# Splitting the softmax step of an attention loop and gathering four small matmuls of an expert loop

### What is the reference?

```python
# heavy attention: 8 heads, head width 64, one null key and value in front
sim = jnp.einsum('bhid,bhjd->bhij', q, k) * dh ** (-0.5)
attn = jax.nn.softmax(sim, axis=-1)
out = jnp.einsum('bhij,bhjd->bhid', attn, v)
...
# experts: E = 8, HID = 2048, R = 16 (low-rank terms)
def _lora_out(g, W, b, A, B):
    base = jnp.einsum('teh,edh->ted', g, W)
    low = jnp.einsum('ter,edr->ted', jnp.einsum('teh,erh->ter', g, A), B)
    return base + low + b
...
h1 = _lora_in(xf, W1, b1, A1, B1)
h3 = _lora_in(xf, W3, b3, A3, B3)
g = jax.nn.silu(h1) * h3
y_e = _lora_out(g, W2, b2, A2, B2)
y = jnp.einsum('te,ted->td', gates, y_e)
```

### What was edited?

In the attention loop the score matmuls are issued as two pieces that signal separately. The one maximum over 2049 columns becomes four over 512 columns, a copy of the last column and a maximum over the five results. The exponential becomes two instructions of 1024 and 1025 columns, and the first eight transposes wait for the first alone. The second copy of transposed weights moves from ScalarE to VectorE. In the expert loop the four A2 matmuls are issued together, after the last of the four hidden blocks, with the same operands and accumulation.

```diff
-        P.do("tensor", sim_mm(),
-             waits=[(S["ex"], B["ex"] + it), (S["vec"], VD0), (S["sgn"], SGN0)],
+        P.do("tensor", simp(0, 2),
+             waits=[(S["ex"], B["ex"] + max(0, 2 * it - 1)), (S["vec"], VD0),
+                    (S["sgn"], SGN0)],
              inc=S["sim"])
+        P.do("tensor", simp(2, 4, withnull=True),
+             waits=[(S["ex"], B["ex"] + 2 * it)], inc=S["sim"])
+        for kc in range(4):
+            P.do("vector", (lambda kc=kc: lambda E:
+                            E.reduce_max(smwk[:, 2 + kc:3 + kc],
+                                         pSIM[:, 512 * kc:512 * kc + 512],
+                                         axis=AX.X))(),
+                 waits=[(S["sim"], B["sim"] + 2 * it + (1 if kc < 2 else 2)),
+                        (S["ex"], B["ex"] + max(0, 2 * (it - 1)))],
+                 drain=True)
+        P.do("vector", lambda E: E.tensor_copy(smwk[:, 6:7], pSIM[:, 2048:2049]),
+             drain=True)
         P.do("vector", (lambda sl=it % 2: lambda E:
-                        E.reduce_max(smwk[:, sl:sl + 1], pSIM[:, 0:2049], axis=AX.X,
+                        E.reduce_max(smwk[:, sl:sl + 1], smwk[:, 2:7], axis=AX.X,
                                      negate=True))(),
...
         P.do("scalar", (lambda sl=it % 2: lambda E:
-                        E.activation(attnbf[:, 0:2049], pSIM[:, 0:2049], AF.Exp,
+                        E.activation(attnbf[:, 0:1024], pSIM[:, 0:1024], AF.Exp,
                                      bias=smwk[:, sl:sl + 1], scale=1.0))(),
              waits=[(S["mx"], B["mx"] + it + 1), (S["tp"], B["tp"] + 3 * it)],
+             inc=S["ex"], drain=True)
+        P.do("scalar", (lambda sl=it % 2: lambda E:
+                        E.activation(attnbf[:, 1024:2049], pSIM[:, 1024:2049], AF.Exp,
+                                     bias=smwk[:, sl:sl + 1], scale=1.0))(),
              inc=S["ex"], drain=True)
...
-        P.do("tensor", tpb(0), waits=[(S["ex"], B["ex"] + it + 1),
+        P.do("tensor", tpb(0), waits=[(S["ex"], B["ex"] + 2 * it + 1),
                                       (S["tes"], B["tes"] + 2 * it)],
...
-        P.do("scalar", lambda E: E.copy(attnT[:, 1024:2048], pT[:, 0:1024]),
+        P.do("vector", lambda E: E.tensor_copy(attnT[:, 1024:2048], pT[:, 0:1024]),
              waits=[(S["tp"], B["tp"] + 3 * it + 2)], inc=S["tes"], drain=True)
...
-                P.do("tensor", (lambda hc=hc, par=par: lambda E:
-                                E.matmul(pMISC[32:48, 0:512],
-                                         a2tqb[par][:, 16 * hc:16 * hc + 16],
-                                         gTq[:, 512 * hc:512 * hc + 512],
-                                         start=(hc == 0), stop=(hc == 3)))(),
-                     waits=[(S["vec"], S["vec"].n)], inc=S["mm2"])
+            def u2mm(par=par):
+                def f(E):
+                    ins = None
+                    for hc in range(4):
+                        ins = E.matmul(pMISC[32:48, 0:512],
+                                       a2tqb[par][:, 16 * hc:16 * hc + 16],
+                                       gTq[:, 512 * hc:512 * hc + 512],
+                                       start=(hc == 0), stop=(hc == 3))
+                    return ins
+                return f
+            P.do("tensor", u2mm(), waits=[(S["vec"], S["vec"].n)], inc=S["mm2"])
```

More of the change, by code:

```diff
@@ L920, in build, with simp @@
         qsl = hq[64 * hr:64 * hr + 64, 2048 * hp + 128 * qc:2048 * hp + 128 * qc + 128]
-        def sim_mm(qsl=qsl, hp=hp, hr=hr):
+        def simp(k0, k1, qsl=qsl, hp=hp, hr=hr, withnull=False):
             def f(E):
[L924 to L932, removed]
-            return f
@@ L934, in build @@
-        P.do("tensor", sim_mm(),
-             waits=[(S["ex"], B["ex"] + it), (S["vec"], VD0), (S["sgn"], SGN0)],
+                ins = None
+                for kc in range(k0, k1):
+                    ins = E.matmul(pSIM[:, 512 * kc:512 * kc + 512], qsl,
+                                   hk[64 * hr:64 * hr + 64,
+                                      2064 * hp + 512 * kc:2064 * hp + 512 * kc + 512],
+                                   start=True, stop=True)
+                if withnull:
+                    ins = E.matmul(pSIM[:, 2048:2049], qsl,
+                                   hk[64 * hr:64 * hr + 64,
+                                      2064 * hp + 2048:2064 * hp + 2049],
+                                   start=True, stop=True)
@@ L937, in build @@
+        P.do("vector", lambda E: E.tensor_copy(smwk[:, 6:7], pSIM[:, 2048:2049]),
+             drain=True)
         P.do("vector", (lambda sl=it % 2: lambda E:
-                        E.reduce_max(smwk[:, sl:sl + 1], pSIM[:, 0:2049], axis=AX.X,
+                        E.reduce_max(smwk[:, sl:sl + 1], smwk[:, 2:7], axis=AX.X,
                                      negate=True))(),
-             waits=[(S["sim"], B["sim"] + it + 1), (S["ex"], B["ex"] + max(0, it - 1))],
              inc=S["mx"], drain=True)
@@ L959, in build @@
              waits=[(S["tp"], B["tp"] + 3 * it + 1)], inc=S["tes"], drain=True)
-        P.do("tensor", tpb(8), waits=[(S["tes"], B["tes"] + 2 * it + 1)],
+        P.do("tensor", tpb(8), waits=[(S["ex"], B["ex"] + 2 * it + 2),
+                                      (S["tes"], B["tes"] + 2 * it + 1)],
              inc=S["tp"])
```

### Where does the old version spend its time?

The page is one execution under the profiler, slowest core; times in us unless marked ns, Lnnn a source line. Parts: engine busy times, 40 slices in busy tenths (PEclk is TensorE's granted clock), DMA queues, the critical chain, the costliest instruction groups (busy, mean ns, idle before and its releaser), DMA issues.

```text
span 9917.4 us, 69556 instructions; the slowest of 8 cores (9870.4 to 9917.4 us)
## 1 busy us (share of the span) xinstructions
PE 5628.9 (57%) x22208; PEld 2117.3 (21%) x22208; DVE 3106.3 (31%) x5168; ACT 1472.6 (15%) x1691; POOL 305.0 (3%) x335
## 2 busy tenths in 40 slices
PE   5400222444444445337777777777777777777776
PEld 1100000122222222012222222222222222222222
DVE  3635444722222222332222222222222222222222
ACT  1020001022222221011111111111111111111111
POOL 0031000000000000000000000000000000000000
PEclk7655555755555556679889999999898899999998
DMA  2200000100000001021011010110201011010100
GB/s 79 47 0 0 0 0 17 30 1 0 0 1 0 0 0 43 0 27 26 13 14 26 13 26 14 20 20 13 27 13 26 14 16 23 14 26 13 27 13 34
DMA packets 149525, 169.10 MB, mean 17 GB/s; under 512 B 55972, under 2 KB 125092, under 8 KB 142772
## 3 DMA queue, kind: packets, MB, share of 16 engines
q0 software_dynamic: 140512, 111.61, 8.1%
q1 hardware_dynamic: 8660, 53.04, 1.5%
HBM read 267.67 MB, written 8.39 MB: 28 GB/s over the span
## 4 chain that ended last, share of the span: by engine, by line
PE 40%; DVE 8%; issue 4%; ACT 4%; DVEq 1%; DMA 0%; POOL 0%; ACTq 0%; PEldq 0%; POOLq 0%
PE pSIM L1318 20%; PE pSIM L1380 11%; ACT gtmp L1341 4%; PE pSIM L1323 3%; DVE gtmp L1346 2%; DVE gTq L1352 2%; PE pMISC L1356 2%; DVE x L1404 2%; PE pMISC L1279 1%; PE pSIM L1386 1%; DVE u2sb L1362 1%; DVEq L155 1%; DMA b3ce<-b3c 0%; PE pSIM L1301 0%; DVE u1sb L1292 0%
## 5 line engine op out<-in xcount | busy, mean ns | idle before, releaser
L1380 PE MATMUL pSIM<-gTq,w2b 128*128 128x512 bf16 x4096 | 1209.4, 443 | 187.5 <-DVE u2sb L1362 107.2
L1346 DVE TENSOR_TENSOR gtmp<-gtmp,gtmp 128x512 bf16<-128x512 bf16 x512 | 217.7, 425 | 3018.2 <-ACT gtmp L1341 3018.2
L1318 PE MATMUL pSIM<-xl2T,w1b 128*128 128x512 bf16 x4096 | 1114.9, 421 | 21.5 <-DVE u3sb L1297 21.5
L1318 PE MATMUL pSIM<-xl2T,w3b 128*128 128x512 bf16 x4096 | 983.1, 383 | 0.0
L1333 ACT ACTIVATE gtmp<-pSIM,b1ce 128x512 bf16<-128x512 f32 x512 | 351.8, 687 | 4095.8 <-PE pSIM L1323 4095.8
L1404 DVE SCALAR_TENSOR_TENSOR x<-pSIM,x 128x512 f32<-128x512 f32 x1024 | 708.1, 691 | 769.1 <-PE pSIM L1380 455.8
L1356 PE MATMUL pMISC<-gTq,a2tqb 128*16 128x512 bf16 x512 | 200.6, 392 | 1115.7 <-DVE gTq L1352 1115.7
L951 PE MATMUL pT<-idbf,attnbf 128*128 128x128 bf16 x2048 | 258.8, 305 | 800.7 <-ACT attnbf L943 633.3
L1380 PEld LDWEIGHTS pSIM<-gTq,w2b 128*128 128x128 bf16 x4096 | 390.0, 108 | 915.6 <-issue 724.1
L1318 PEld LDWEIGHTS pSIM<-xl2T,w1b 128*128 128x128 bf16 x4096 | 388.2, 105 | 602.7 <-issue 302.7
L1318 PEld LDWEIGHTS pSIM<-xl2T,w3b 128*128 128x128 bf16 x4096 | 360.8, 98 | 497.1 <-issue 141.1
(11 more groups left out here) (258 smaller groups left out, 4697.0 us busy)
## 6 DMA issues: line engine op xcount, KB each, us to landing
w1b<-w1q POOLq DMA_DIRECT2D x32, 1024.0 KB, 9.6
w3b<-w3q POOLq DMA_DIRECT2D x32, 1024.0 KB, 15.6
w2b<-w2q POOLq DMA_DIRECT2D x32, 1024.0 KB, 19.2
xs<-xT SPq DMA_DIRECT2D x24, 1024.0 KB, 4.9
xc<-xT SPq DMA_DIRECT2D x16, 1024.0 KB, 4.9
out<-x SPq DMA_DIRECT2D x8, 1024.0 KB, 10.2
wst<-wqkv POOLq DMA_DIRECT2D x8, 256.0 KB, 4.2
cos<-cos SPq DMA_DIRECT2D x1, 1024.0 KB
```

What stands on the lines that cost most here:

```text
L1318: E.matmul(pSIM[:, 512 * bank:512 * bank + 512], wb[:, 512 * dc + 128 * hc:512 * dc + 128 * hc + 128], xl2T[:, 2048 * dc + 512 * tc: 2048 ...
L1346: P.do("vector", lambda E: E.tensor_mul(gtmp1[:, :], gtmp1[:, :], gtmp2[:, :]), waits=[(S["scl"], S["scl"].n), (S["scl2"], S["scl2"].n), ( ...
L1380: ins = E.matmul(pch(yb), w2b[par][:, 1024 * hc + 128 * dc: 1024 * hc + 128 * dc + 128], gTq[:, 512 * hc:512 * hc + 512], start=(hc == 0), ...
```

### How long did it take before?

| | |
|---|---|
| time before, median of 2 runs (lowest to highest) | 9942.55 us (9923.91 to 9961.19) |
| the profiled execution's own time | 9918.97 us |
| its span, slowest core | 9917.4 us |
| spans of the 8 cores | 9870.4 to 9917.4 us |
| TensorE matmul busy | 5628.9 us (57%) |
| VectorE busy | 3106.3 us (31%) |
| ScalarE busy | 1472.6 us (15%) |
| heavy attention, first to last exponential | 1992 to 3821 us of the span |
| experts | from about 4150 us to the end |

### What did the forecast say?

TensorE, with its in-order queue, was taken to set the time in the experts, and a chain of steps in attention. Savings of 837 + 99 + 50 + 25 = about 1010 us gave 8930 us, range 8770 to 9110 us.

### Did it help?

Faster: a run takes 10.7% less time than it did.

The changed kernel took 8924.32 us (median of 11 runs) beside 9977.1 us for the kernel before (10 runs): ratio 0.8935, 95% interval 0.8895 to 0.8974. The forecast of 8930 us, range 8770 to 9110 us, held. In some executions of a kernel, before and after the change, the four cores of one die show a lower granted clock than the others and the time is some per cent longer: the medians in this document count all executions, the ratios and their intervals only the others.

What follows compares the result with a forecast made beforehand.

Steps and rivals of the forecast that it cites:

- 837 us for the freed waits: Experts: 384 of the 512 TensorE waits before the A2 matmuls go, saving 837 us, with no new wait expected.
- 99 us from the clock of the h1 groups: Experts, h1 groups after the A2 wait: three quarters of their 132 us excess over h3 goes, saving 99 us.
- 50 us less in the output groups, from the clock: Experts, output groups after the last wait, which stays: they also lose time to the clock; 50 us counted as saved.
- 25 us for attention: Attention loop: a net 0.2 us gained in each of 128 iterations, 25 us, with first transposes some 0.85 us sooner.
- The split of the maximum: Attention: pieces take about 3.4 us against 2.29 us, begun about 1 us earlier; nothing to 0.4 us lost.
- The way to the other side: Experts granted only the half level: 2300 us more against 860 us saved, about 11,400 us; slower by over 2%, chance 0.01.

### Why was the prediction right, and where its terms were off?

**The main cause.** The kernel went from 9977.1 to 8924.32 us because TensorE no longer waits between the hidden blocks of the experts; attention adds about one part in ten. Its queue is in order, and the small A2 matmul of each block waited for two activations and two multiplications, with the next block's large matmuls, which needed none of them, behind it; the forecast was built on this. Before, 512 such waits cost 1115.7 us; after, 128 cost 271.0 us. With the A2 matmuls gathered but an empty instruction waiting at the old places, 877.9 us of idle time came back and the kernel took 9883.77 us, ratio 0.9913 to the kernel before, where the changed kernel has 0.8935. Gathering A2 alone, with attention as before, gave 0.8994.

**837 us for the freed waits: right.** The idle time fell by 844.7 us. No new wait took its place: in the timeline of the changed kernel the h1 and h3 groups follow each other every 2.15 us at full clock, and ScalarE and VectorE finish their part of a block within the next one.

**99 us from the clock of the h1 groups: right, a little too small.** The forecast was that the clock falls in the waits, so that some h1 groups start at the half level, and that three quarters of the excess of h1 over h3, 132 us, would go. The h1 groups fell by 110.4 us, to 1004.5 us beside 994.1 for h3, so nearly the whole excess went, and rose to 1103.5 us when the waits were put back. Both groups hold some 20 us that came from the stretches in which this core was granted 0.81: with the maximum in one instruction again, a run without such stretches, they took 982.9 and 974.0 us.

**50 us less in the output groups, from the clock: wrong, and of the wrong sign.** They rose from 1209.4 to 1293.9 us. The step that failed was to expect that fewer falls in the blocks would also spare the groups behind the last wait. That wait stayed, followed by a second one for `u2sb` or `u2bf`, and in one pass of the trace the granted clock went from 1.00 to 0.64 there. With eight discarded matmuls in the last wait the output groups took 1022.6 us and the kernel 8603.63 us, ratio 0.8616: more work, 3.6% less time. So it is the idle time at the end of a pass that brings the half level there, not the density of the loop. The Trainium skill, "TensorE: Matmul & The Clock Gate", section "What's actually happening", says that "the default state is throttled, and activity releases the throttle"; by that rule, matmuls in the wait keep the clock up, and the 0.98 granted with the wait filled against 0.87 without agrees. The rise itself comes with the removal of the waits between the blocks: with an empty instruction waiting at the old places, and everything else as changed, an output matmul took 447 ns in the mean, beside 467 in the changed kernel and 443 before. Why fewer waits in the blocks bring more half level behind the last one, no run settles.

**25 us for attention: too small.** The stretch from first to last exponential fell by 85 us (1829 to 1744), and attention alone gave ratio 0.9891. Two terms were mis-sized. The copy moved to VectorE was not counted at all, and is worth 44 us: it takes 0.69 us there and 1.01 us on ScalarE, 41 us over 128 iterations, and with it put back on ScalarE the stretch was 44 us longer. The split of the maximum was put at 0 to 0.4 us an iteration and costs 87 us, 0.68 us each, as one run with the maximum in one instruction showed (1656.3 us for the stretch): four pieces, a copy and a last maximum take 3.6 us from start to end where one instruction takes 2.29, and begin 0.87 us earlier behind score matmuls at the half level but only 0.26 us earlier behind those at full clock, since VectorE still has two copies of the iteration before to do. What is left, 85 - 44 + 87 = 128 us or 1.0 us an iteration, is for the split exponential (in one iteration of each trace, the first transposes start 1.26 us after the exponential does, 2.12 us before the change) and for score matmuls that run at full clock in some iterations; these two were not run apart.

**The sum.** 1010 us were forecast, the two profiled spans differ by 972 us and the medians by 1053 us: the profiled execution before, 9918.97 us, was faster than all ten timed ones (9920.33 at the least), and the slowest core of the profiled one after had the 460 us at 0.81. Against the profiled spans, the terms for attention (60 us too small) and for the output groups (134 us too large) cancelled in part, and the A2 matmuls gave 28 us that were not counted. The forecast was close for the right main reason and by some luck in the small ones.

**The way to the other side.** The forecast named one danger: the denser expert loop would be granted only the half level, for 2300 us more. That did not come about. The h1 and h3 groups of the cores without stretches at 0.81 ran at full clock nearly throughout (383 and 381 ns a matmul on core 0), and with the wait filled, in a denser loop still, the experts were granted 0.98. But the clock was held down in another way. In the profiled execution of the changed kernel all four cores of one die were granted 0.81 for 215 to 460 us of their spans. On the slowest core eight matmuls took 2.28 us there instead of 1.90, and h1 and h3 together took 42 us more on it than on core 0 (1998.6 against 1956.9 us). The same page of the Trainium skill, section "Seeing it yourself", tells of a limiter that takes a die to 13/16 of the clock, which is 0.81, once three of its cores run dense matmuls. The level and the whole die agree; but all eight cores run this loop, one die had the level and only in part of the time, and in the profiled execution with the wait filled no core had it. What starts and ends it here, no run settles.

### What carries over to other kernels?

In an in-order queue, look for a cheap instruction that waits for other engines while the work behind it doesn't: its idle time can be read from one row of the page, and here it was most of the gain, 844.7 of 972 us, because the other engines kept up with the faster queue. An idle TensorE cost twice here, once for the wait and once for matmuls after it that ran at half clock; where the wait could not be moved, discarded matmuls in it paid for themselves. Splitting a reduction to overlap it with its producer pays only if the fixed costs of the pieces are less than what overlaps: here 1.3 us more work bought 0.3 to 0.9 us of earlier start, and the kernel with the whole maximum and the rest of the change was faster, 8814.42 us in one run. And a mean granted clock hides levels: the 0.87 of the changed kernel's experts is made of 1.00, 0.81 and 0.50, and only short windows on each core tell them apart.

### What did the hardware show that I had not expected?

- Adding 1024 matmuls of 128x512, 243.2 us busy, made the kernel 3.6% faster: they stood where TensorE was idle for 2.11 us a pass, and the granted clock of the experts rose from 0.87 to 0.98 (from 0.89 on a core without stretches at 0.81).
- TensorE had three granted levels here, not two. In four of the eight profiled executions (the changed kernel, the changed kernel with its waits put back, with the copy put back, and with attention changed alone) exactly the four cores of one die were granted 0.81 in stretches that add up to 95 to 732 us a core; in the other four (the kernel before, A2 gathered alone, the wait filled, the maximum in one instruction) no core was. All eight cores ran the same program each time.
- In one pass of the changed kernel, after idle times of 2.11 and 1.63 us with 1.04 us of work between, groups of four output matmuls took 1.86 to 1.89 us instead of 1.04 us; in one pass with the wait filled, after 0.28 and 1.46 us idle, eight took 1.89 us at once.
- VectorE copied 128x1024 bf16 from PSUM in 0.69 us, the time of 128x512 f32 from PSUM (the cast of the gate, 0.69 us), and ScalarE took 1.01 us. The Trainium skill, "VectorE: DVE Perf Modes", section "Why PSUM operands drop a tier", allows bf16 from PSUM twice the rate of f32, and this copy agrees.
- The maximum on VectorE took 691 ns for 512 f32 columns from PSUM and 2292 ns for 2049. By these two numbers an estimate is 1.04 ns a column and 0.16 us for each piece, and the four pieces, 3.07 us from start to end, leave about 0.1 us between two of them.
